# The head of an attention layer: which weight slices are split, in what order, and who loads x

## The chip, the cores and the metric

The kernel runs on all 8 cores of one Trainium2 chip; each core computes 512 of the 4096 output rows, with no traffic between cores. The metric is the device time of the slowest core, in microseconds: 238.82 is the median of three runs of the kernel before (238.47 to 238.96). Each core has TensorE (PE in the profile; its weight loads are PEld), VectorE (DVE), ScalarE (ACT), GpSimd (POOL), SyncE (SP, which issues DMAs here; SPq is its queue) and 16 DMA engines.

## The reference, cut to what matters

```python
def reference(x, adj, key, value, Wq, bq, Wk, bk, Wv, bv, Wm, bm):
    h = jnp.maximum(_layernorm(x, axis=-1), 0.0)
    q = h @ Wq.T + bq;  k = key @ Wk.T + bk;  v = value @ Wv.T + bv
    scores = jnp.einsum('nd,md->nm', q, k) / N ** 0.5
    s = scores * adj
    s = jnp.where(jnp.abs(s) < 1e-05, -1e9, s)
    return x + (softmax(s, axis=-1) @ v) @ Wm.T + bm
```

N is 4096 and D is 512; everything is float32. The kernel never forms k or v: it computes q, then K = q times Wk (512 rows by 512), multiplies that with the raw keys, and multiplies the probabilities with the raw values. Wv and Wm are folded into one 512x512 matrix M, the product of both, which is applied to the attention output at the end.

## The kernel before

Precision. A product in which both operands are "split" is three matmuls: an operand is written as a high part (a rounded copy of the reduced type, by ScalarE, `weight_to_hi`) and a low part (operand minus high part, by VectorE, `weight_to_lo`), and `three` multiplies high by high, high by low and low by high. An operand that is not split goes through PE in plain float32.

The head, which the change is about, stands in front of the score loops. All four weight matrices are cut into four slices of 128 rows (k = 0 to 3). M is accumulated slice by slice in four PSUM banks (`m_product(k)`, `solo` in the profile). Before, slices 0, 1 and 2 of Wm and Wv are used unsplit (`UNSPLIT = 3`): slice 0 in halves of 256 columns (L256), slices 1 and 2 as 128x512 products (L262), and slice 3 split (L243). Meanwhile VectorE takes statistics of x's four blocks of 128 rows (L552, L553), ScalarE takes the square root (L456), VectorE forms the reciprocal with a Newton step (L556 to L564), and both normalise two blocks each (L567, L459). PE transposes the blocks (L281), ScalarE and VectorE make h's parts with the relu (L468, L577), and PE computes q in `duo` banks with Wq's slices. q's parts (`turned`, L481, L592) times Wk's slices give K in the same `solo` banks that M had, so M's parts must have been taken out first (L473, and L540 with `m_parts`). A row that the biases add to all scores (`row_bc`, L594 to L599, then L306) is needed before the third slice of K. Then come 16 pairs of key blocks (the scores) and 16 of value blocks.

The order on each engine is the order in the code; there is no scheduler. Each engine waits on semaphores at the places named in the code. SyncE issues all loads: three for slice 0, x's first block, slice 1, x's other three blocks, the other slices, then the keys (`raw`) and the adjacency chunks. GpSimd only fills constants.

## Time and profile before

| | us |
|---|---|
| median of three runs | 238.82 (238.47 to 238.96) |
| the profiled execution, its own time | 238.33 |
| its span, first to last instruction, slowest core | 236.6 |
| spans of the eight cores | 235.6 to 236.6 |
| PE busy | 228.8 |
| VectorE busy | 193.0 |
| ScalarE busy | 137.4 |
| GpSimd busy | 1.8 |

The granted TensorE clock is 1.000 on every core. All times below are from the start of the span on core 7, the slowest one. PE's busy time is that of pipelined matmuls whose ends are modelled, so their starts are the better guide. A plain float32 matmul stands as two records.

### The profile page before, as it was taken

To read this page: it belongs to the slowest core of one execution; us is meant where nothing else is said; L and a number is where in the kernel's file an instruction comes from. 1 tells how busy PE (TensorE), PEld (TensorE's weight loads), DVE (VectorE), ACT (ScalarE), POOL (GpSimd) and SP (SyncE) were. 2 spreads that over 40 slices of the span, in tenths; PEclk is the share of its full clock that TensorE was granted. 3 is DMA by queue.
4 is the path that set the end of the run, shared out by engine and by line. 5 is a ranking of instruction groups with operands and counts; after the bars stand their busy time and mean duration, and the time that the engine had idled before them with its cause. 6 is when DMAs were issued, how large, how long until landed. Compare 5 with 4: busy or idle time off the path is not lost.

```text
span 236.6 us, 2732 instructions; the slowest of 8 cores (235.6 to 236.6 us)
## 1 busy us (share of the span) xinstructions
PE 228.8 (97%) x1008; PEld 185.9 (79%) x1008; DVE 193.0 (82%) x208; ACT 137.4 (58%) x153; POOL 1.8 (1%) x10
## 2 busy tenths in 40 slices
PE   4998999999999999999999999999999999999994
PEld 3656887888888888888888888888888878888884
DVE  0449979665989888889886969999997999997952
ACT  2069765628767777667699979757219854001300
POOL 3000000000000000000000000000000000000000
PEclk9999999999999999999999999999999999999999
DMA  5999992265756657493740222224322630000022
GB/s 148 304 310 322 221 320 108 90 155 150 226 152 208 183 175 226 137 265 98 241 166 22 91 90 89 89 91 152 116 93 86 163 106 0 0 0 0 3 89 89
DMA packets 10333, 32.95 MB, mean 139 GB/s; under 512 B 1232, under 2 KB 1872, under 8 KB 9296
## 3 DMA queue, kind: packets, MB, share of 16 engines
q1 hardware_dynamic: 10320, 32.78, 45.3%
q8 instruction: 8, 0.13, 0.2%
q14 instruction: 5, 0.04, 0.1%
HBM read 31.73 MB, written 1.05 MB: 139 GB/s over the span
## 4 chain that ended last, share of the span: by engine, by line
PE 84%; DVE 5%; DMA 3%; ACT 2%; issue 2%; SPq 1%; DVEq 0%; ACTq 0%
PE duo L243 53%; PE solo L243 30%; DMA rows<-x 3%; DVE parts L540 2%; DVE scores L658 2%; ACT rows L459 1%; SPq L186 1%; ACT L456 1%; DVE hq L540 1%; ACT hq L450 0%; DVE sums L673 0%; PE duo L306 0%; SPq L183 0%; DVE solo L684 0%; SPq L205 0%
## 5 line engine op out<-in xcount | busy, mean ns | idle before, releaser
L243 PE MATMUL duo<-hq,parts 128*128 128x512 f32 x480 | 112.3, 390 | 0.0
L243 PEld LDWEIGHTS duo<-hq,parts 128*128 128x128 f32 x480 | 90.0, 188 | 18.6
L243 PE MATMUL solo<-turned,parts 128*128 128x512 f32 x192 | 46.8, 392 | 0.0
L243 PEld LDWEIGHTS solo<-turned,parts 128*128 128x128 f32 x192 | 36.0, 188 | 8.1 <-issue 0.7
L540 DVE TENSOR_TENSOR parts<-raw,parts 128x1024 fp32r<-128x1024 f32 x32 | 38.9, 1217 | 0.0
L243 PE MATMUL solo<-hq,parts 128*128 128x512 f32 x144 | 35.6, 392 | 0.3 <-DVE solo L684 0.3
L423 ACT ACTIVATE parts<-raw 128x1024 fp32r<-128x1024 f32 x32 | 33.4, 1049 | 0.9 <-DMA raw<-stream 0.9
L243 PEld LDWEIGHTS solo<-hq,parts 128*128 128x128 f32 x144 | 26.8, 188 | 6.2 <-DVE solo L684 0.7
L624 DVE TENSOR_TENSOR scores<-duo,rows 128x1024 f32<-128x1024 f32 x16 | 19.6, 1224 | 11.6 <-PE duo L243 11.4
L428 ACT ACTIVATE duo<-row_bc 128x1024 f32<-128x1024 f32 x16 | 16.4, 1027 | 21.6 <-DVE scores L624 21.6
L440 ACT ACTIVATE scores<-scores 128x1024 f32<-128x1024 f32 x16 | 16.9, 1056 | 13.3 <-DVE scores L658 13.2
L639 DVE TENSOR_TENSOR lowest<-lowest,scores 128x1024 f32<-128x1024 f32 x16 | 19.5, 1221 | 0.3
L673 DVE TENSOR_TENSOR sums<-sums,scores 128x1024 f32<-128x1024 f32 x14 | 17.1, 1222 | 0.9
L630 DVE SCALAR_TENSOR_TENSOR scores<-scores 128x1024 f32<-128x1024 f32 x13 | 15.8, 1216 | 0.0
L436 ACT ACTIVATE scores<-scores,steep_bias 128x1024 f32<-128x1024 f32 x13 | 15.0, 1154 | 0.4
L434 ACT ACTIVATE scores<-scores 128x1024 f32<-128x1024 f32 x13 | 13.6, 1046 | 0.0
L243 PE MATMUL duo<-turned,parts 128*128 128x512 f32 x48 | 13.3, 389 | 0.0
L540 DVE TENSOR_TENSOR hq<-scores,hq 128x1024 fp32r<-128x1024 f32 x8 | 9.7, 1218 | 3.4 <-ACT hq L450 3.4
L658 DVE TENSOR_TENSOR scores<-scores,solo 128x1024 f32<-128x1024 f32 x10 | 12.1, 1213 | 0.2 <-PE solo L334 0.2
L528 ACT ACTIVATE turned<-solo 128x512 fp32r<-128x512 f32 x3 | 1.8, 599 | 18.1 <-PE solo L243 18.1
L540 DVE TENSOR_TENSOR turned<-scores,turned 128x1024 fp32r<-128x1024 f32 x8 | 9.7, 1218 | 1.9 <-ACT turned L450 1.9
L243 PEld LDWEIGHTS duo<-turned,parts 128*128 128x128 f32 x48 | 9.0, 188 | 1.9
(98 smaller groups left out, 167.8 us busy)
## 6 DMA issues: line engine op xcount, KB each, us to landing
raw<-stream SPq DMA_DIRECT2D x32, 512.0 KB, 3.7
rows<-adj_chunks SPq DMA_DIRECT2D x8, 1024.0 KB, 6.8
scores<-weights SPq DMA_DIRECT2D x14, 256.0 KB, 8.1
rows<-x SPq DMA_DIRECT2D x4, 256.0 KB, 6.7
rows<-x SPq DMA_DIRECT2D x1, 1024.0 KB, 8.2
out<-rows SPq DMA_DIRECT2D x3, 256.0 KB, 2.1
scores<-opening SPq DMA_DIRECT2D x2, 192.0 KB, 2.6
out_bias<-bm SPq DMA_DIRECT2D x1, 256.0 KB, 15.0
```

What stands on the lines that cost most here:

```text
L243: last = nc.tensor.matmul(to, w(a), m(b), start=start and n == 0, stop=stop and n == len(PARTS) - 1, skip_group_check=seeds)
L423: nc.scalar.activation(piece_part(s, 0), raw[:, s % RAW, :], ACT.Copy).then_inc(piece_hi, 1)
L428: nc.scalar.activation(duo[g % 2][:, :, :], both(row_bc[:, :]), ACT.Copy).then_inc(seeded, 1)
L434: nc.scalar.activation(steep_of(g), pair_of(g), ACT.Abs).then_inc(abs_done, 1)
L436: nc.scalar.activation(steep_of(g), steep_of(g), ACT.Relu, bias=steep_bias[:, :], scale=-STEEP).then_inc(steep, 1)
L440: nc.scalar.activation(pair_of(g), pair_of(g), ACT.Exp, scale=-1.0 / SCORE_DIV).then_inc(exped, 1)
L540: nc.vector.tensor_tensor(to, x, dt_hi.bitcast(F32), ALU.subtract).then_inc(lo_sem, 1)
L624: nc.vector.tensor_tensor(pair_of(g), duo[g % 2][:, :, :], rows[:, c % 2, 2 * (g % 2):2 * (g % 2) + 2, :], ALU.mult).then_inc(scored, 1)
L630: nc.vector.scalar_tensor_tensor(out=pair_of(g), in0=steep_of(g), scalar=PENALTY, in1=pair_of(g), op0=ALU.min, op1=ALU.subtract).then_inc( ...
L639: nc.vector.tensor_tensor(lowest[:, :, :], lowest[:, :, :], pair_of(g), ALU.min).then_inc(low_done, 1)
L658: nc.vector.tensor_tensor(pair_of(g), pair_of(g), both(bank(4 if first else 1)), ALU.subtract).then_inc(shifted, 1)
L673: nc.vector.tensor_tensor(sums[:, :, :], pair_of(0) if g == 1 else sums[:, :, :], pair_of(g), ALU.add).then_inc(summed, 1)
```

## The change

Eight things in the head; the score and value loops are untouched.

- Slices 1 and 2 of Wm and Wv are split too, so only slice 0 is unsplit.
- The low parts of slices 1 and 2 (four tiles of 128x512) are made by GpSimd, all others by VectorE. A new semaphore, `pool_lo`, counts them.
- PE's order: slice 0, slice 1, transposes, slice 2, q, slice 3, K. Before it was 0, 1, 2, transposes, 3, q, K.
- M's parts are taken out of PSUM behind q's parts, on ScalarE and on VectorE.
- Weights lie in DRAM two slices side by side, so one transfer of 4 KB a row brings two of them; x too, so two transfers bring it.
- x is issued by ScalarE; SyncE waits for x's first half before it issues slice 2 and what follows.
- ScalarE calls the square root once on a constant at the start.
- Slice 1's parts have their home in a slot of `parts` that Wk's first slices take later; `m_used` guards it and the slot of slice 2.

```diff
-UNSPLIT = 3
-OPENING = 768
+OPENING = 384
+HEAD = 2 * KC
...
-WEIGHT_SPLITS = [(i, k) for k in range(UNSPLIT, KC) for i in (WM, WV)] + [(i, k) for i in (WQ, WK) for k in range(KC)]
+WEIGHT_SPLITS = [(i, k) for k in (1, 2) for i in (WM, WV)] + [(WQ, k) for k in range(KC)]
+WEIGHT_SPLITS += [(i, 3) for i in (WM, WV)] + [(WK, k) for k in range(KC)]
+BY_POOL = 4
...
+        def head_piece(i, k):
+            return k if i in (WM, WV) else KC + 2 * (i - WQ) + k // 2
+        def home_of(n):
+            return scores[:, PAIRS + 2 * n:PAIRS + 2 * n + 2, :].rearrange("p a b -> p (a b)")
...
         def weight_part(i, part, k):
-            slot, at = (0, i) if i in (WM, WV) else ((1 if i == WQ else 3) + k // 2, k % 2)
+            slot, at = ((3 if k == 1 else 0), i) if i in (WM, WV) else ((1 if i == WQ else 3) + k // 2, k % 2)
...
         def weight_ready(eng, i, k):
             eng.wait_ge(weight_hi, ORDER[i, k])
-            eng.wait_ge(weight_lo, ORDER[i, k])
+            if ORDER[i, k] <= BY_POOL:
+                eng.wait_ge(pool_lo, ORDER[i, k])
+            else:
+                eng.wait_ge(weight_lo, ORDER[i, k] - BY_POOL)
...
             def _(sp):
+                def load_weights(n):
+                    sp.dma_start(home_of(n), weights[bass.ts(n - 1, P), :]).then_inc(head_in[n], 16)
...
-                load_x(0)
-                load_weight(WM, 1)
-                load_weight(WV, 1)
-                for t in range(1, T):
-                    load_x(t)
...
+                sp.dma_start(home_of(0)[:, 0:OPENING], opening).then_inc(opening_in, 16)
+                sp.dma_start(home_of(0)[:, OPENING:2 * D], opening_rest).then_inc(head_in[0], 16)
+                load_weights(1)
+                sp.wait_ge(x_in[0], 16)
+                load_weights(2)
+                load_weights(head_piece(WQ, 0))
+                load_weights(head_piece(WQ, 2))
+                load_weights(3)
+                load_weights(head_piece(WK, 0))
+                load_weights(head_piece(WK, 2))
...
             def _(pe):
-                for k in range(KC - 1):
-                    m_product(k)
+                m_product(0)
+                m_product(1)
...
-                m_product(KC - 1)
+                m_product(2)
...
+                m_product(3)
...
             def _(act):
                 def weight_to_hi(i, k):
-                    act.wait_ge(head_in[i][k], 16)
+                    act.wait_ge(head_in[head_piece(i, k)], 16)
+                    if i == WK and k < 2:
+                        act.wait_ge(m_used, 1)
+                    elif i in (WM, WV) and k == KC - 1:
+                        act.wait_ge(m_used, 2)
...
+                act.wait_ge(eps_ready, 1)
+                nc.scalar.activation(std[:, 0:1], eps_bias[:, :], ACT.Sqrt).then_inc(root_there, 1)
+                for n in range(T // 2):
+                    act.dma_start(rows[:, 0, 2 * n:2 * n + 2, :].rearrange("p t d -> p (t d)"),
+                                  x[bass.ts(n, P), :]).then_inc(x_in[n], 16)
...
             def _(pool):
+                nc.gpsimd.memset(eps_bias[:, :], EPS).then_inc(eps_ready, 1)
...
+                for k in (1, 2):
+                    for i in (WM, WV):
+                        pool.wait_ge(weight_hi, ORDER[i, k])
+                        nc.gpsimd.tensor_tensor(weight_part(i, 1, k), raw_weight(i, k), weight_part(i, 0, k).bitcast(F32),
+                                                ALU.subtract).then_inc(pool_lo, 1)
```

PE around the transposes, before. `solo<-scores` with 128x512 are the plain products of slice 2 (slice 1's four stand ahead of them), `duo<-ident,rows` the transposes, `solo<-parts` the split slice 3.

```order
L262 MATMUL solo<-scores 128x512 [waits head_in1_2,head_in0_2]
L262 MATMUL solo<-scores 128x512 x3
L281 MATMUL duo<-ident,rows 128x128 [waits normed,ident_ready]
L281 MATMUL duo<-ident,rows 128x128 x3
L281 MATMUL duo<-ident,rows 128x128 [waits normed_too]
L281 MATMUL duo<-ident,rows 128x128 x3
L281 MATMUL duo<-ident,rows 128x128 [waits normed]
L281 MATMUL duo<-ident,rows 128x128 x3
L281 MATMUL duo<-ident,rows 128x128 [waits normed_too]
L281 MATMUL duo<-ident,rows 128x128 x3
L243 MATMUL solo<-parts 128x512 [waits weight_hi,weight_lo]
L243 MATMUL solo<-parts 128x512 x11
```

PE at the same place, after (the name `solo<-parts` is now slice 1 ahead of the transposes and slice 2 behind them):

```order
L251 MATMUL solo<-parts 128x512 [waits weight_hi,pool_lo]
L251 MATMUL solo<-parts 128x512 x11
L287 MATMUL duo<-ident,rows 128x128 [waits normed,ident_ready]
L287 MATMUL duo<-ident,rows 128x128 x3
L287 MATMUL duo<-ident,rows 128x128 [waits normed_too]
L287 MATMUL duo<-ident,rows 128x128 x3
L287 MATMUL duo<-ident,rows 128x128 [waits normed]
L287 MATMUL duo<-ident,rows 128x128 x3
L287 MATMUL duo<-ident,rows 128x128 [waits normed_too]
L287 MATMUL duo<-ident,rows 128x128 x3
L251 MATMUL solo<-parts 128x512 [waits weight_hi,pool_lo]
L251 MATMUL solo<-parts 128x512 x11
```

One split slice has come in front of the transposes in place of the two plain ones, and slice 2 now stands where slice 3 stood.

PE between q and K, before. `duo<-hq,parts` is q's last slice, `solo<-turned,parts` is K.

```order
L243 MATMUL duo<-hq,parts 128x512 [waits h_hi,h_lo,weight_lo,weight_hi]
L243 MATMUL duo<-hq,parts 128x512 x11
L243 MATMUL solo<-turned,parts 128x512 [waits q_lo,q_hi,m_lo,weight_lo,weight_hi]
L243 MATMUL solo<-turned,parts 128x512 x2
L243 MATMUL solo<-turned,parts 128x512 [waits m_lo]
```

The same place, after:

```order
L251 MATMUL duo<-hq,parts 128x512 [waits h_hi,h_lo,weight_lo,weight_hi]
L251 MATMUL duo<-hq,parts 128x512 x11
L251 MATMUL solo<-parts 128x512 [waits weight_hi,weight_lo]
L251 MATMUL solo<-parts 128x512 x11
L251 MATMUL solo<-turned,parts 128x512 [waits q_lo,q_hi,m_lo,weight_lo,weight_hi]
L251 MATMUL solo<-turned,parts 128x512 x2
L251 MATMUL solo<-turned,parts 128x512 [waits m_lo]
```

Slice 3 of M has come between them, and K's first group waits for M's low parts as it did before.

ScalarE's start, before: `parts<-scores` are high parts of weights, `rows<-rows` the normalisation.

```order
L453 ACT_TABLE_LOAD
L453 ACTIVATE ones_hi<-ones 128x128 [waits ones_ready]
L456 ACT_TABLE_LOAD [waits var_ready]
L456 ACTIVATE std<-mean_var,eps_bias 128x4 [waits eps_ready]
L459 ACTIVATE rows<-rows,newton,rstd 128x512 [waits rstd_ready]
L459 ACTIVATE rows<-rows,newton,rstd 128x512
L403 ACTIVATE parts<-scores 128x512 [waits head_in0_3]
L403 ACTIVATE parts<-scores 128x512 [waits head_in1_3]
L403 ACTIVATE parts<-scores 128x512 [waits head_in2_0]
L403 ACTIVATE parts<-scores 128x512 [waits head_in2_1]
```

ScalarE's start, after:

```order
L468 ACT_TABLE_LOAD
L468 ACTIVATE std<-eps_bias 128x1 [waits eps_ready]
L470 DMA rows<-x 128x1024 x2
L473 ACTIVATE ones_hi<-ones 128x128 [waits ones_ready]
L417 ACTIVATE parts<-scores 128x512 [waits head_in1] x2
L478 ACTIVATE std<-mean_var,eps_bias 128x4 [waits var_ready,root_there]
L481 ACTIVATE rows<-rows,newton,rstd 128x512 [waits rstd_ready]
L481 ACTIVATE rows<-rows,newton,rstd 128x512
L417 ACTIVATE parts<-scores 128x512 [waits head_in2] x2
L417 ACTIVATE parts<-scores 128x512 [waits head_in4] x2
```

The table load stands alone at the start, x's two transfers and slice 1's high parts have come ahead of the square root, and slice 2 stands where slice 3 stood.

## Rows read from the trace of the kernel before

**Rows 1.** Page: busy time by engine, and the chain by engine.
```profile
PE 228.8 (97%) x1008; PEld 185.9 (79%) x1008; DVE 193.0 (82%) x208; ACT 137.4 (58%) x153; POOL 1.8 (1%) x10
...
PE 84%; DVE 5%; DMA 3%; ACT 2%; issue 2%; SPq 1%; DVEq 0%; ACTq 0%
```

**Rows 2.** Chain of waits, in order: start us, us, what.
```profile
4.46 7.59 DMA rows<-x
...
13.07 1.28 ACT L456
15.70 1.52 ACT rows L459 x2
17.77 1.30 DVE parts L540 x2
19.21 3.01 PE solo L243 x12
22.22 10.88 PE duo L243 x48
33.10 5.54 PE solo L243 x24
...
44.98 19.04 PE duo L243 x84
```

**Rows 3.** Timeline, PE and its weight loads: start us, us, engine, line.
```profile
3.48 5.86 PE L256 MATMUL solo<-scores 128*128 128x256 f32 x16 [3.48 <-DMA scores<-opening]
...
9.18 7.40 PE L262 MATMUL solo<-scores 128*128 128x512 f32 x16
...
12.88 0.30 PEld L262 LDWEIGHTS solo<-scores 128*128 128x128 f32 x2 [0.94 <-DMA scores<-weights]
...
16.42 1.91 PE L281 MATMUL duo<-ident,rows 128*128 128x128 f32 x16
```

**Rows 4.** Timeline, SyncE's issues.
```profile
3.52 1.38 SPq L186 DMA_DIRECT2D rows<-x  x3
```

**Rows 5.** Windows: length, busy (count) by engine, clock, DMA share, GB/s.
```profile
0.00:5.00 5.00, 1.51 (x4) 1.25 (x5) 0.00 (x0) 1.59 (x2) 1.80 (x10) 1.00 0.49 121
4.00:5.00 1.00, 1.00 (x4) 0.75 (x3) 0.00 (x0) 0.00 (x0) 0.00 (x0) 1.00 0.38 137
5.00:10.00 5.00, 5.00 (x16) 3.75 (x15) 0.88 (x2) 0.00 (x0) 0.00 (x0) 1.00 0.95 281
8.00:9.00 1.00, 1.00 (x7) 0.84 (x5) 0.05 (x1) 0.00 (x0) 0.00 (x0) 1.00 1.00 297
10.00:12.00 2.00, 2.00 (x6) 0.95 (x5) 1.63 (x4) 0.00 (x0) 0.00 (x0) 1.00 1.02 364
```

**Rows 6.** Timeline: VectorE and ScalarE in the head.
```profile
10.15 0.69 DVE L552 BATCH_NORM_STATS2 bn<-rows 128x6 f32<-128x512 f32 x1 [2.10 <-DMA rows<-x]
...
11.67 0.18 DVE L553 BATCH_NORM_AGGREGATE mean_var<-bn 128x2 f32<-128x6 f32 x1
...
14.36 0.30 ACT L456 ACTIVATE std<-mean_var,eps_bias 128x4 f32<-128x4 f32 x1
...
17.12 2.18 ACT L403 ACTIVATE parts<-scores 128x512 fp32r<-128x512 f32 x4
...
17.77 1.89 DVE L540 TENSOR_TENSOR parts<-scores,parts 128x512 fp32r<-128x512 f32 x3 [1.20 <-ACT parts L403]
```

**Rows 7.** Groups of instructions, GpSimd alone.
```profile
L820 POOL MEMSET lowest<- 128x1024 f32 x1 | 1.0, 951 | 0.0
L816 POOL TENSOR_SCALAR_AFFINE_SELECT ident<-ident 128x128 f32<-128x128 f32 x1 | 0.3, 292 | 0.2 <-POOL ident L814 0.2
L813 POOL MEMSET ones<- 128x128 f32 x1 | 0.2, 204 | 0.3 <-POOLq L847 0.3
```

**Rows 8.** Timeline: VectorE behind q.
```profile
31.88 2.73 DVE L592 SCALAR_TENSOR_TENSOR turned<-duo,vecs,turned 128x512 fp32r<-128x512 f32 x4 [1.64 <-ACT turned L481]
...
35.36 2.32 DVE L596 SCALAR_TENSOR_TENSOR row_bc<-duo,vecs,row_bc 128x512 f32<-128x512 f32 x3
```

More of the change, by code:

```diff
@@ L833 @@
     stream = np.concatenate([keys, values], axis=0)
[L834 removed]
+    slices = lambda a: np.asarray(a).reshape(-1, P, D)
+    beside = lambda blocks: np.concatenate([np.concatenate(two, axis=1) for two in zip(blocks[0::2], blocks[1::2])], axis=0)
+    wm, wv = slices(np.asarray(L0_gnn_Wm).T), slices(L0_gnn_Wv)
+    weights = beside([s for k in range(1, KC) for s in (wm[k], wv[k])] + list(slices(np.asarray(L0_gnn_Wq).T)) + list(slices(L0_gnn_Wk)))
     vecs = np.stack([np.asarray(v).reshape(KC, P).T for v in (L0_gnn_bq, L0_gnn_bk, L0_gnn_bv)], axis=1).reshape(P, 3 * KC)
[L836 to L838 removed]
+    opening = np.concatenate([wm[0][:, 0:D // 2], wv[0][:, 0:P]], axis=1)
+    opening_rest = np.concatenate([wm[0][:, D // 2:], wv[0][:, P:]], axis=1)
     x, adj = np.asarray(x), np.asarray(adj)
@@ L843 @@
         chunks = adj[mine].reshape(ROWS, C, SUBS, P).transpose(1, 3, 2, 0).reshape(C * P, SUBS * ROWS)
-        arrays = {"x": x[mine], "opening": opening, "opening_rest": wv[:, 2 * P:], "weights": weights, "stream": stream, "adj_chunks": chunks, "vecs_in": vecs,
+        arrays = {"x": beside(slices(x[mine])), "opening": opening, "opening_rest": opening_rest, "weights": weights, "stream": stream, "adj_chunks": chunks, "vecs_in": vecs,
                   "bm": np.asarray(L0_gnn_bm)}
```

92 lines of the change are left out of this document (37 added, 55 removed).

## The prediction

> **What bounds the kernel now.** Read the engine shares first, then the chain. TensorE (PE) is busy 97% of the span, and 84% of the chain that ended last is PE [rows 1]; the reader is to see that nothing but matmuls sets the end over most of the span. The chain in order of time shows where this begins. Until 22 us it runs through other things: x's transfer until 12.07, statistics, a table load with the square root, ScalarE's normalisations, two low parts on VectorE, then the twelve matmuls of slice 3 of M. From 19.21 on PE goes from M's slice 3 (19.21) to q (22.22), to K (33.10) and to the scores (44.98) with no wait between them [rows 2]. So the head decides by one number only: when PE enters the stretch without gaps, and how much work stands from there to the scores. Before, it enters at 19.21, with slice 3 of M (3.01), q (10.88) and K behind it. I count each change against that point.
>
> PE's own head is close beside this chain. Slice 0 runs from 3.48, slices 1 and 2 in plain float32 from 9.18 to about 16.4, with a wait of 0.94 for slice 2's weights, and the 16 transposes from 16.42 take 1.91 [rows 3]. Had x been there earlier, before could have used little of it. The change has to mend both sides.
>
> **Split slices on PE.** A plain float32 product of 128x512 is two records; eight such products (slices 1 and 2) fill 7.40 less the wait of 0.94 that lies inside, or 6.5 to 6.9, about 0.84 each [rows 3]. A split one is three matmuls at 10.88/48 = 0.227, so 0.68 [rows 2]. Eight times the difference is 1.3 to 1.4 less PE work. But this work was in front of the transposes, beside the wait for x. In the new order slice 1 alone stands before the transposes; slice 2 stands between them and q, and slice 3 between q and K. From the transposes on PE has two slices where it had one: 12 x 0.227 = 2.72 **more** behind the point where the gaps end. Everything turns on whether slice 2 starts 2.72 before 19.21, at 16.49. If it starts at S, the end moves by S + 2.72 - 19.21.
>
> **When x is there.** Before, SyncE issues two pieces of the opening, its rest, x's first block, two weight slices and x's other three, the last of them by 4.90 [rows 4]; that is 0.52 + 0.26 + 0.52 + 0.79 = 2.10 MB up to the last x, which is in at 12.07. The new program has the same 2.10 MB (opening 0.52, slice 1 0.52, x 1.05) in front of its last x. The DMA queues were short of work in one place: 137 GB/s from 4 to 5 us at a share of 0.38, against 281 as the mean from 5 to 10 and 364 from 10 to 12 [rows 5]. Five issues where there were nine, from two engines, can fill that hole: one microsecond at 300 instead of 137 is 0.16 MB, half a microsecond. x's last half then lands at 11.0 if the rate stays 281, and 9.3 if it is like that of 10 to 12 (2.10 MB / 364 = 5.8, from about 1.7, plus 1.8 between moving that byte and the end of the wait for it: before, 0.60 MB had moved by 5, 2.01 by 10, so 2.10 by 10.2, and x was in at 12.07). Bounds: 12.07 (nothing gained) and 8.8. I take 10.0, between the two rates. Behind slice 1 SyncE waits for x's first half, so nothing else shares the engines until then; slice 2 comes some 2 us after that, by 12, before ScalarE asks for it. Slice 1 was in by 9.18 before, when PE took it without a wait [rows 3]; it now stands in front of the same or fewer bytes but shares with x: 8.5 to 10.5, I take 9.3.
>
> The Trainium skill (DMA: Bandwidth & Descriptors, Issuing engines are not separate DMA queues) says that DMAs of several engines run on the same 16 DMA engines, and that another issuer saves only issue time. By that rule alone x would land at 12.07 less the hole; if instead ScalarE's queue took more than its half, x would land before 9.3. The shares from 5 to 12, near 1 [rows 5], agree with the rule, and no run here shows two issuers at once.
>
> **The chain from x to the normalised rows.** x lands in halves, so after the second VectorE has two blocks to do: 10.15 to 11.85 before, 1.70 [rows 6], instead of 0.9 for one (the last x is in at 12.07 and the table load begins at 13.07): +0.8. The table load of 1.28 [rows 2] goes from here, since the square root is called once at the start and the copies after it kept the table before. Square root 0.30, about 0.1 to start, then 1.04 to ScalarE's first row and 1.52 for two. With x at 10.0: statistics 11.7, root 12.1, rows 13.1 to 14.65, against 17.22. This chain gains 2.6. ScalarE's two high parts of slice 1 (0.545 each, four in 2.18 [rows 6]) lie at 9.4 to 10.5, in front of the root and beside the wait.
>
> **GpSimd's low parts.** No row has a two-input operation on GpSimd. What it has: a memset of 128x128 takes 0.20 and of 128x1024 0.95, so 0.8 ns an element for one stream and 0.10 fixed; affine_select with a read and a write takes 0.29 for 128, 1.5 ns an element [rows 7]. One more stream by the same step is 2.2 ns: 512 x 2.2 + 0.10 = 1.2 us, the value I take. Bounds: 0.63, what VectorE pays (three in 1.89 [rows 6]), and 1.8, two affine_selects of that size; sharing with VectorE falls within it. The instruction sits behind nothing but small memsets; behind it on GpSimd are only the memsets for the scores at 45 us.
>
> **The sum.** Slice 1: weights 9.3, first high part done 10.0, low parts 10.05 to 11.25 to 12.45, matmuls 12.55 to 15.3. Transposes 15.4 to 17.3 (rows would be ready by 14.65, so slice 1 holds them up by about a microsecond). Slice 2: high parts 15.1 and 15.65, low parts 15.2 to 16.4 to 17.6, so PE begins at S = 17.7. VectorE and ScalarE meanwhile do h and Wq (h ready from about 18.5), and q starts behind slice 2 with no gap. 17.7 + 2.72 - 19.21 = **+1.2 us**. Note that even with free low parts the transposes end at 17.3 in this picture unless slice 1's weights come sooner: two floors, GpSimd twice and PE's queue.
>
> **Behind q.** Before, q ends at 33.10 [rows 2], VectorE's q parts at 34.61, and the row for K's third slice at 37.68 [rows 8], needed 5.54 after q's end. Now four M parts come between: VectorE ends them 2.5 later (0.63 each), at q's end + 4.1, and the row at q's end + 7.1; PE needs them from + 2.7, one each 0.68, and the row at + 8.2. K's first group wants M's first low part at + 2.72, done at + 2.2. Slack 0.5 and 1.0: cost nil. If that cover goes, PE waits a few tenths. Piece 1 is split later, with 10 us to spare. The reload of x at the end in wider rows is behind scores and not on the chain: nil.
>
> Own time: 238.33 for a span of 236.6 (1.7 around it); 238.33 + 1.2 = 239.5. The median of the three runs shown is 0.49 above the profiled one, so against it the forecast is 238.82 + 1.2 = **240.0**.
>
> **Rivals.**
> Early x and a quick GpSimd (faster). x at 8.8, slice 1 at 8.5, low part 0.63: rows until 13.45; slice 1 10.6 to 13.35; transposes to 15.35; S = 15.45; -1.0, 237.8. For it: the hole in the DMA row and the gone table load. Against: it needs both bounds at once, or a queue order that favours slice 1.
> A draw. x at 9.0, slice 1 at 8.8, low part 0.87: matmuls 11.4 to 14.15, transposes to 16.15, S = 16.2; -0.3, 238.5. Within 0.2% (0.48), which a measurement of this kernel can't tell from no change.
> The clock falls (slower). In slice 0 PE has 4 records of 256 columns from 4 to 5 us, and 7 from 8 to 9, with a granted clock of 1.00 in both rows [rows 5]: the early pace is that of 1.2 GHz, the later one of 2.4. It rose with PE busy, and the longest idle after that was the 0.94. The new program leaves PE idle from slice 0's end (about 9.7) to 12.55, and again between slices 1 and 2 but for transposes. If the pace halves there, slice 1 takes 5.4, ends at 18.0, transposes 20.0, S = 20.1: +3.6, 242.4, more if slice 2 is slow too. It decides from the point where slice 1's low parts are over 2 us behind slice 0. Against: 2.9 is no long gap, and in before the transposes and a wait of 0.88 in front of slice 3 cost no pace.
> The Trainium skill (TensorE: Matmul & The Clock Gate, Part 4: PE-mode transpose) says that transposes don't count as busy for the clock; by it, slice 2 after 2.4 us of transposes and waiting is the place in danger. The trace shows 2.8 us of the same kind before slice 3 (16.4 to 19.2) and full pace behind it.
>
> **Chances.** Forecast with its own range of +0.5 to +2.5 (239.3 to 241.3): 0.48. Early and quick: 0.20. Draw: 0.18. Clock: 0.10. The M parts or the row late behind q, up to +2: 0.04. Some of the early case and of the draw lie on each other's side: faster 0.22, within 0.2% 0.20, slower 0.58. The range, 237.7 to 241.9, takes in the early case to its end and leaves out most of the clock's.
>
> **What would show it.** The first statistics pair ends near 9.5 and the second near 11.7; one table load at the start; four GpSimd subtractions of about 1.2; slice 1's matmuls at 12.5; the transposes straight behind them; a wait for GpSimd of a few tenths in front of slice 2; slice 2 at 17.7 and q at 20.4; no wait between q, slice 3 and K; scores at 46.2 instead of 44.98. The forecast is wrong if slice 2 starts before 16.9, or if PE's matmuls there show half their pace.

## The result, and the profile after

The changed kernel takes 242.82 us in the median of six runs (242.54 to 245.06), against 238.82 (238.47 to 238.96) for the kernel before. The ratio is 1.019 (95% interval 1.015 to 1.023): 1.9% slower. Some executions of several kernels, the kernel before among them, showed a mean clock of 0.82 to 0.89 on cores of one die and took 259 to 274 us; they are in no figure of this document. The profiled execution took 242.71, with a span of 240.9 on core 7, the slowest; the other cores have 239.3 to 240.7. Every core's mean granted clock is 1.00 in that execution.

The page after; its first line answers to [rows 1]:

```profile
PE 228.7 (95%) x1016; PEld 188.1 (78%) x1016; DVE 194.3 (81%) x208; ACT 138.8 (58%) x157; POOL 7.2 (3%) x14
...
q10 hardware_dynamic: 288, 1.05, 1.8%
...
PE 84%; DVE 6%; DMA 4%; issue 2%; ACT 2%; POOLq 1%; POOL 1%; DVEq 0%; ACTq 0%
```

PE is as busy as before (228.7 against 228.8) in a longer span, so the time was lost in waits. The q10 line is new: a hardware queue, its packets, MB and share. Before, one queue carried all the loads; now x's 1.05 MB travels in a second one.

The chain of waits after, in order of time (start us, us, what), beside [rows 2]:

```profile
14.41 1.05 DVE newton L580
...
18.20 1.27 POOL parts L845
...
21.29 2.97 PE solo L251 x12
24.26 10.88 PE duo L251 x48
35.14 8.16 PE solo L251 x36
...
49.65 19.04 PE duo L251 x84
```

The gaps on PE end at 21.29, with slice 2. From there to the scores there is no wait; each row starts where the one above it ends. The scores start at 49.65 instead of 44.98, 4.67 later. By the prediction's own identity, 21.29 + 2.72 - 19.21 = 4.80. Everything is decided ahead of 21.29. Two things on that chain stand out: a Newton step on VectorE with 1.05 us, and GpSimd's low parts. The timeline of core 7 shows both (start us, us, engine, line, operation; in brackets the idle time before and what ended it):

```profile
4.07 1.22 PE L265 MATMUL solo<-scores 128*128 128x256 f32 x2 [4.07 <-DMA scores<-opening]
...
8.29 6.13 PE L265 MATMUL solo<-scores 128*128 128x256 f32 x14 [3.00 <-DMA scores<-opening_rest]
...
12.06 0.69 DVE L575 BATCH_NORM_STATS2 bn<-rows 128x6 f32<-128x512 f32 x1 [3.21 <-DMA rows<-x]
12.23 1.15 ACT L417 ACTIVATE parts<-scores 128x512 fp32r<-128x512 f32 x2 [9.80 <-DMA scores<-weights]
...
12.94 2.48 POOL L845 TENSOR_TENSOR parts<-scores,parts 128x512 fp32r<-128x512 f32 x2 [11.30 <-ACT parts L417]
...
14.41 1.04 DVE L580 SCALAR_TENSOR_TENSOR newton<-mean_var,rstd 128x4 f32<-128x4 f32 x1
15.48 0.16 DVE L582 SCALAR_TENSOR_TENSOR newton<-newton,rstd 128x4 f32<-128x4 f32 x1
...
15.57 3.01 PE L251 MATMUL solo<-parts 128*128 128x512 f32 x12 [1.15 <-POOL parts L845]
...
17.50 2.18 ACT L417 ACTIVATE parts<-scores 128x512 fp32r<-128x512 f32 x4
...
18.20 2.95 POOL L845 TENSOR_TENSOR parts<-scores,parts 128x512 fp32r<-128x512 f32 x2 [2.77 <-ACT parts L417]
...
21.29 2.97 PE L251 MATMUL solo<-parts 128*128 128x512 f32 x12 [0.96 <-POOL parts L845]
```

The reader is to see three things. Two records of slice 0 run at 4.07, and then PE waits 3.00, until 8.29, for the opening's rest. Slice 0 ends at 14.42 where it ended at 9.34 before, 5.1 later: 0.6 from the later start, 3.0 from this wait, and 1.5 because its records go slower (the fourteen behind the wait take 0.44 each, where the sixteen before took 0.37). Slice 1's weights are there at 12.23. And the Newton step at 14.41, on 128x4 elements, takes 1.04 where the next one takes 0.16: it ends at 15.45, when GpSimd's second low part ends (12.94 + 2.48 = 15.42).

The windows of core 7, as in [rows 5], show what the transfers did:

```profile
0.00:5.00 5.00, 0.93 (x2) 0.50 (x2) 0.00 (x0) 1.68 (x3) 0.88 (x8) 1.00 0.52 124
4.00:5.00 1.00, 0.93 (x2) 0.50 (x2) 0.00 (x0) 0.00 (x0) 0.00 (x0) 1.00 0.78 210
5.00:10.00 5.00, 2.00 (x5) 1.44 (x5) 1.64 (x4) 0.00 (x0) 0.00 (x0) 1.00 0.97 255
```

The hole from 4 to 5 us did fill (210 GB/s for 137). But the next five microseconds moved 255 GB/s instead of 281, so by 10 us 0.62 + 1.28 = 1.90 MB had come, against 0.60 + 1.41 = 2.01 before.

Core 7 has the latest S (the start of slice 2). Core 7 and all cores, against what was predicted:

| | predicted | core 7 | all cores |
|---|---|---|---|
| opening's rest in use | not late | 8.29 | 7.09 to 8.56 |
| slice 1's weights | 9.3 (8.5 to 10.5) | 12.23 | 10.68 to 12.23 |
| x's last half | 10.0 (8.8 to 12.07) | 12.06 | 9.59 to 12.06 |
| slice 1's matmuls | 12.55 | 15.57 | 14.03 to 15.57 |
| slice 2's matmuls, S | 17.7 | 21.29 | 19.55 to 21.29 |

### The profile page after: what moved, and what is told of

Same layout as the page of the kernel before. It is cut to its first block, busy times and chain, and to the rows that moved or that the text cites. A ratio compares the mean times of both kernels' runs of the same rounds, so it can differ in the third digit from the quotient of the medians.

```text
span 240.9 us, 2752 instructions; the slowest of 8 cores (239.3 to 240.9 us)
## 1 busy us (share of the span) xinstructions
PE 228.7 (95%) x1016; PEld 188.1 (78%) x1016; DVE 194.3 (81%) x208; ACT 138.8 (58%) x157; POOL 7.2 (3%) x14
## 3 DMA queue, kind: packets, MB, share of 16 engines
q10 hardware_dynamic: 288, 1.05, 1.8%
HBM read 31.73 MB, written 1.05 MB: 136 GB/s over the span
## 4 chain that ended last, share of the span: by engine, by line
PE 84%; DVE 6%; DMA 4%; issue 2%; ACT 2%; POOLq 1%; POOL 1%; DVEq 0%; ACTq 0%
PE duo L251 52%; PE solo L251 31%; DMA rows<-x 4%; DVE scores L680 2%; DVE parts L563 1%; POOLq L192 1%; ACT rows L481 1%; DVE bn L575 1%; POOL parts L845 1%; DVE hq L563 0%; ACT hq L464 0%; DVE newton L580 0%; DVE sums L695 0%; PE duo L315 0%; DVE solo L706 0%
## 5 line engine op out<-in xcount | busy, mean ns | idle before, releaser
L646 DVE TENSOR_TENSOR scores<-duo,rows 128x1024 f32<-128x1024 f32 x16 | 19.6, 1224 | 11.6 <-PE duo L251 11.4
L417 ACT ACTIVATE parts<-scores 128x512 fp32r<-128x512 f32 x14 | 7.7, 623 | 11.0 <-DMA scores<-weights 9.8
L265 PE MATMUL solo<-scores 128*128 128x256 f32 x16 | 7.4, 641 | 7.1 <-DMA scores<-opening 4.1
L680 DVE TENSOR_TENSOR scores<-scores,solo 128x1024 f32<-128x1024 f32 x10 | 12.2, 1219 | 0.2 <-PE solo L343 0.2
```

Of the source, the lines that this page charges most:

```text
L646: nc.vector.tensor_tensor(pair_of(g), duo[g % 2][:, :, :], rows[:, c % 2, 2 * (g % 2):2 * (g % 2) + 2, :], ALU.mult).then_inc(scored, 1)
L680: nc.vector.tensor_tensor(pair_of(g), pair_of(g), both(bank(4 if first else 1)), ALU.subtract).then_inc(shifted, 1)
```

## The experiments

Two theories were put up. One: GpSimd is the cost, by its own duration and by what it does to VectorE. The other: the two queues are the cost, since the order in which the bytes arrive is no longer the program's. Each experiment below is a few edits of the kernel after or before, and each ratio is to the kernel before on the same chip.

### GpSimd or VectorE

Kernel after, with the low parts of slices 1 and 2 on VectorE: those of slice 1 ahead of its Newton steps, those of slice 2 behind the rows it normalises:

```diff
+                weight_to_lo(WM, 1)
+                weight_to_lo(WV, 1)
...
+                weight_to_lo(WM, 2)
+                weight_to_lo(WV, 2)
...
-                        nc.gpsimd.tensor_tensor(weight_part(i, 1, k), raw_weight(i, k), weight_part(i, 0, k).bitcast(F32),
-                                                ALU.subtract).then_inc(pool_lo, 1)
```

> The changed kernel with one thing undone: VectorE, not GpSimd, makes the four low parts of slices 1 and 2 (slice 1's behind the statistics, slice 2's behind the normalisation). Theory A (GpSimd's 1.24 a tile and the blocking between it and VectorE are a large part of the loss): slice 1's matmuls start 1.9 after its weights are there instead of 3.4, the second Newton instruction is back at 0.16, slice 2 starts at the end of the transposes, 1.6 to 2.2 earlier; the run is 240.6 to 241.3. Theory B (the loss is the late weights and the new order alone): slice 2 moves by less than 0.5 and the run stays at 242.3 or more.

Measured: 241.03 (240.41 to 241.49), ratio 1.010 (1.007 to 1.012), so faster than the kernel after by 1.7 us (medians, each against its own before) to 2.3 (profiled executions, 240.41 for 242.71). Core 7 of this kernel has nearly the same arrival of slice 1 as after:

```profile
12.07 1.15 ACT L414 ACTIVATE parts<-scores 128x512 fp32r<-128x512 f32 x2 [9.64 <-DMA scores<-weights]
...
12.77 1.26 DVE L560 TENSOR_TENSOR parts<-scores,parts 128x512 fp32r<-128x512 f32 x2
...
14.15 0.16 DVE L579 SCALAR_TENSOR_TENSOR newton<-mean_var,rstd 128x4 f32<-128x4 f32 x1
14.18 3.21 PE L248 MATMUL solo<-parts 128*128 128x512 f32 x12
...
18.89 3.01 PE L248 MATMUL solo<-parts 128*128 128x512 f32 x12
```

Two low parts take 1.26 here and 2.48 there, the Newton step 0.16 for 1.04, and slice 2 starts at 18.89 with no wait. S is 2.40 earlier, of which 0.16 is the earlier arrival; the rest, 2.2, is GpSimd on this path. It is not the whole loss: the kernel is still 1% slower than before. And slice 0, late as in after (it ends at 14.62 on core 7), is now what slice 1 follows: on cores 2, 6 and 7 slice 1's matmuls start right behind it, without a wait.

Does the long Newton step come from GpSimd? The kernel before, with three subtractions added on GpSimd at the end of the statistics; their result is not used, and nothing else that matters here is changed:

```diff
+                pool.wait_ge(var_ready, T)
+                nc.gpsimd.tensor_tensor(scores[:, 8, :], lowest[:, 0, :], lowest[:, 1, :], ALU.subtract)
+                nc.gpsimd.tensor_tensor(scores[:, 9, :], lowest[:, 0, :], lowest[:, 1, :], ALU.subtract)
+                nc.gpsimd.tensor_tensor(scores[:, 10, :], lowest[:, 0, :], lowest[:, 1, :], ALU.subtract).then_inc(pool_set, 1)
```

> The kernel before, with three GpSimd subtractions of 128x512 with two inputs in scratch tiles that nothing reads, started when the statistics are done, so they run beside the square root, Newton's steps and the normalisation. Theory A (a VectorE instruction with two SBUF inputs waits until the running GpSimd instruction ends, and the other way round): at least one of Newton's steps takes about 1 us instead of 0.16, the normalised rows come 1 to 2.5 later, slice 3 starts as much later, some 240 to 241. Rival (Newton's long step in the changed kernel had another cause): all steps stay at 0.16 and the time at 238.8.

Measured: 239.88 in one run, beside 238.55 for before. The timeline of its core 1:

```profile
14.59 1.26 POOL L824 TENSOR_TENSOR scores<-lowest 128x512 f32<-128x512 f32 x1
...
15.13 0.74 DVE L557 SCALAR_TENSOR_TENSOR newton<-mean_var,rstd 128x4 f32<-128x4 f32 x1
...
15.81 1.26 POOL L825 TENSOR_TENSOR scores<-lowest 128x512 f32<-128x512 f32 x1
...
15.90 1.19 DVE L559 SCALAR_TENSOR_TENSOR newton<-newton,rstd 128x4 f32<-128x4 f32 x1
17.12 0.16 DVE L561 SCALAR_TENSOR_TENSOR rstd<-newton,rstd 128x4 f32<-128x4 f32 x1
```

The first Newton step ends at 15.87, with GpSimd's second subtraction (15.85); the next at 17.09, with its third (17.07). The one behind it takes 0.16. The reciprocal at 14.92, which has one input, takes its 0.18 beside GpSimd. All eight cores show the same pair, 0.74 and 1.19. So the cost is a wait until the other engine's instruction ends, not a share.

The same with three memsets of 128x1024 in place of the subtractions:

```diff
+                nc.gpsimd.memset(scores[:, 8:10, :], 0.0)
+                nc.gpsimd.memset(scores[:, 10:12, :], 0.0)
+                nc.gpsimd.memset(scores[:, 12:14, :], 0.0).then_inc(pool_set, 1)
```

> The same place in the kernel before, but GpSimd runs three memsets of 128x1024 (0.95 each, no input) instead of the subtractions. Theory A, narrow form (only GpSimd instructions that read block VectorE): Newton's steps stay at 0.16, 238.8. Wide form (any GpSimd instruction blocks it): one step of up to 0.9, about 239.5 to 240.5.

Measured: 238.81 in one run. A memset runs from 15.03 for 0.95, and the Newton step inside it is as short as ever:

```profile
15.03 0.95 POOL L825 MEMSET scores<- 128x1024 f32 x1
15.05 0.16 DVE L557 SCALAR_TENSOR_TENSOR newton<-mean_var,rstd 128x4 f32<-128x4 f32 x1
...
15.25 0.16 DVE L559 SCALAR_TENSOR_TENSOR newton<-newton,rstd 128x4 f32<-128x4 f32 x1
```

What holds VectorE up is a GpSimd subtraction, which reads two tiles, and not a memset, which only writes; no run has a GpSimd instruction with one input at this place. And it does so only where VectorE's own instruction has two inputs in SBUF: the statistics blocks (0.69 and 0.66) and the relu with its operand in PSUM (three in 1.89) keep their time beside GpSimd. It goes the other way too: in the kernel after GpSimd's second pair took 2.95 for 2.48, beside one low part on VectorE that took 0.83 for 0.63. The Trainium skill (SBUF — State Buffer, Who interferes with whom) says that a VectorE instruction with two SBUF inputs contends with a GpSimd instruction that reads SBUF, not with one that only writes it, and calls the port pair that the two share "an exclusive lock". By that rule, the trace agrees: 1.19 beside the subtraction, 0.16 beside the memset.

### One queue or two

Kernel after, with x issued by SyncE behind slice 1, and no wait for x's first half; GpSimd's part is left:

```diff
-                sp.wait_ge(x_in[0], 16)
+                for n in range(T // 2):
+                    sp.dma_start(rows[:, 0, 2 * n:2 * n + 2, :].rearrange("p t d -> p (t d)"),
+                                 x[bass.ts(n, P), :]).then_inc(x_in[n], 16)
...
-                for n in range(T // 2):
-                    act.dma_start(rows[:, 0, 2 * n:2 * n + 2, :].rearrange("p t d -> p (t d)"),
-                                  x[bass.ts(n, P), :]).then_inc(x_in[n], 16)
```

> The changed kernel with x issued by SyncE again, behind slice 1 (wide transfers kept, no wait for x in front of slice 2); GpSimd keeps its low parts. Theory A (two queues shared the 16 DMA engines, so the opening's rest and slice 1 came late): the opening's rest is there by 5.5 instead of 8.3, slice 1 by 9.5 instead of 10.7 to 12.2, x's last half no later than 12; slice 1's matmuls start near 12.7; GpSimd is done before Newton's steps, which take 0.16 each; slice 2 starts about 1.0 earlier, 241.6 to 242.0. Rival (arrival times follow the bytes, whoever issues): nothing arrives over 0.5 earlier, 242.8.

Measured: 243.84 (243.72 to 244.05), ratio 1.022 (1.020 to 1.023). It is not faster than after, against the expectation; its median is a microsecond longer, but the intervals of the two ratios overlap. Its slowest core, 0:

```profile
5.58 6.03 PE L266 MATMUL solo<-scores 128*128 128x256 f32 x14 [0.63 <-DMA scores<-opening_rest]
...
9.35 1.15 ACT L418 ACTIVATE parts<-scores 128x512 fp32r<-128x512 f32 x2 [6.92 <-DMA scores<-weights]
...
10.61 0.69 DVE L573 BATCH_NORM_STATS2 bn<-rows 128x6 f32<-128x512 f32 x1 [10.61 <-DMA rows<-x]
...
20.55 4.57 PE L252 MATMUL solo<-parts 128*128 128x512 f32 x12 [2.71 <-POOL parts L843]
```

and one window of the same core, inside slice 2 (columns as in [rows 5]):

```profile
22.00:23.00 1.00, 1.00 (x4) 0.71 (x3) 1.00 (x2) 0.00 (x0) 0.00 (x0) 0.50 0.96 328
```

The transfers did what the theory said: the rest is in use by 5.58 and slice 1 at 9.35 (7.65 to 9.35 over the cores), some 3 us earlier than in after, and where the prediction had put it. x's first half comes with its second, at 9.2 to 10.6, and VectorE then has four blocks of statistics in a row, to 13.9. S is 20.55, still bound by GpSimd. And a second loss appears: slice 2 takes 4.57 instead of 2.97, with a granted clock (the third number from the right in the window) of 0.50 from 22 to 23, the 1.2 GHz level. PE had waited 2.71 before it, with the transposes ahead. Six cores had this wait (2.70 or 2.71); slice 2 lost its pace on three of them, 0, 3 and 6. On cores 5 and 7 it was slice 1 that took 4.5, after waits of 2.22 and 2.40.

Both undone: low parts of slice 1 on VectorE between x's two halves, those of slice 2 behind the rows, and x by SyncE behind slice 1:

```diff
+                    if t == T // 2:
+                        weight_to_lo(WM, 1)
+                        weight_to_lo(WV, 1)
```

> Both undone: VectorE makes the low parts (slice 1's between x's halves), SyncE issues x behind slice 1. What is left of the change is the order of the slices on PE, the split slices, the wide transfers and the early square root. Theory A: slice 1 from about 11.3, transposes to about 17.1, slice 2 at 17.7, so +1.2 against the kernel before, 239.8 to 240.4. Theory B (the order of the slices alone costs what was lost): 241.5 or more.

Measured: 242.04 (241.26 to 242.40), ratio 1.014 (1.011 to 1.016); 239.8 to 240.4 had been expected, so this too missed. Core 1, the slowest:

```profile
12.24 1.26 DVE L558 TENSOR_TENSOR parts<-scores,parts 128x512 fp32r<-128x512 f32 x2
13.64 4.58 PE L249 MATMUL solo<-parts 128*128 128x512 f32 x12 [4.30 <-DVE parts L558]
```

The weights are there at 8.21, but the low parts stand behind x's first half in VectorE's order, and that comes at 10.62. PE is idle for 4.30, and the slice takes 4.58. So slice 1 first in one queue means x late, and what VectorE does in between is nothing.

A third order, x's first half ahead of slice 1 and its second behind, all by SyncE, low parts as in the last kernel:

```diff
+                load_x(0)
                 load_weights(1)
...
-                sp.wait_ge(x_in[0], 16)
+                load_x(1)
```

> The changed kernel with VectorE's low parts and one queue, now in the order opening, rest, x's first half, slice 1, x's second half, slice 2. It is the picture on which the forecast stood: rest by 5.5, x's first half at 8, slice 1 at 9.5 to 10.5, x's second half by 12, low parts of slice 1 on VectorE between the halves. Theory A (the forecast's identity held and its arrival times and GpSimd's part failed): slice 2 starts at 18.0 to 18.6, the end moves by that + 2.72 - 19.21, so +1.5 to +2.1: 240.2 to 240.8. Rival (the order of the slices costs more than 2.72): 241.5 or more.

Measured: 241.06 in the median of four runs (240.43 to 241.33), ratio 1.010 (1.008 to 1.012). Expected were 240.2 to 240.8, so the profiled run (240.43) lies in it and the median just above. Core 0, which kept its clock:

```profile
9.90 1.15 ACT L418 ACTIVATE parts<-scores 128x512 fp32r<-128x512 f32 x2 [7.47 <-DMA scores<-weights]
...
12.01 2.96 PE L252 MATMUL solo<-parts 128*128 128x512 f32 x12 [2.52 <-DVE parts L561]
...
15.64 1.94 PE L288 MATMUL duo<-ident,rows 128*128 128x128 f32 x16 [0.67 <-DVE rows L591]
...
18.59 2.97 PE L252 MATMUL solo<-parts 128*128 128x512 f32 x12 [1.01 <-DVE parts L561]
```

This is the best of the new order that was found, level with the kernel of the first experiment. Slice 1 starts 3.3 us earlier than on the same core of after (15.28), but the transposes wait for the rows, and slice 2 waits a microsecond for its parts, whose high halves stand behind the rows on ScalarE. S is 18.2 to 18.8 over the cores. The prediction's break-even was 16.49.

The arrivals are thus shown to depend on the queue, but one queue by itself gained no time on the new order: the ratios are 1.019 for after and 1.022 with one queue, and with VectorE's low parts 1.010 with two queues and 1.014 or 1.010 with one. Each one-queue order makes something else late. With slice 1 first (7.3 to 9.4 over the cores of three kernels), x's first half comes at 9.2 to 10.6. With x's first half first (7.6 to 9.0), slice 1 comes at 9.7 to 10.3.

The queue by itself: the kernel before, with x's four narrow blocks issued by ScalarE, nothing else:

```diff
-                load_x(0)
...
-                for t in range(1, T):
-                    load_x(t)
...
+                for t in range(T):
+                    act.dma_start(rows[:, 0, t, :], x[bass.ts(t, P), :]).then_inc(x_in[t], 16)
```

> The kernel before with x's four blocks issued by ScalarE at its start, everything else by SyncE in the old order; transfers as narrow as before. Theory A (the two queues share the 16 DMA engines from the first byte, so what stands in front on SyncE's queue comes later): the opening's rest is there at 7 to 8 instead of 5.3, slice 0 ends 2 to 3 later, x's last block is no earlier than 11; PE's plain slices end later than 16.4, the run is 240 to 242. Rival (the changed kernel's late rest comes from the wide transfers): the rest is there by 5.5, 238.8.

Measured: 240.47 in one run, beside 238.55. Core 5:

```profile
5.06 0.69 DVE L551 BATCH_NORM_STATS2 bn<-rows 128x6 f32<-128x512 f32 x1 [5.06 <-DMA rows<-x]
...
8.22 4.99 PE L253 MATMUL solo<-scores 128*128 128x256 f32 x14 [2.10 <-DMA scores<-opening]
...
13.05 7.03 PE L259 MATMUL solo<-scores 128*128 128x512 f32 x16
```

Beside the same core of before, x's first block comes at 5.06 instead of 7.24, and the pieces PE wants come later: the opening's second piece at 8.22, with a wait of 2.10 that before did not have, and the plain slices begin at 13.05 instead of 9.96. So a second queue makes the opening late even with narrow rows. Two queues take from the same engines from the first byte on, and x pushes back what should be first. The Trainium skill (DMA: Bandwidth & Descriptors, Queues, rings and completion order) says that each DMA engine goes round the queues that have work, packet by packet. By that rule, the trace agrees: x gains 2.2 us here, and the opening loses what the wait shows.

### The clock

The kernel with both undone, and ten products of constants on PE between slice 0 and slice 1, whose result is not used:

```diff
+                pe.wait_ge(ones_ready, 1)
+                for n in range(10):
+                    nc.tensor.matmul(bank(n % 4)[:, 0:P], ones[:, :], ones[:, :], start=True, stop=True)
```

> The run with both undone (VectorE's low parts, x by SyncE behind slice 1), with ten matmuls of a constant tile by itself added on PE between slice 0 and slice 1, into banks that the transposes overwrite; nothing reads them. Theory C (slice 1 took 4.58 instead of 3.0 on four cores because PE had stood idle for 2.2 to 4.3 and its clock had fallen): with 2.1 of the idle filled, slice 1 takes 3.0 on all cores, the granted clock stays at 1.00, and the run is 1.0 to 1.6 faster than that one: 240.4 to 241.0. Rival (the slow slice comes from elsewhere, such as the operands' arrival): 242.0 and slice 1 at 4.5 on some cores.

Measured: 241.43 (241.27 to 243.18), ratio 1.013 (1.009 to 1.017); 240.4 to 241.0 had been expected. The pace was kept on six cores and lost on cores 0 and 7, where the slice took 4.58 and 4.59. The time did not move (the ratio without the filler is 1.014). The filler (2.39 us) shortened the last idle stretch, to 1.83 and 2.13 on those two and to 1.59 or less on the others.

Taken over the 24 cores of the three kernels with low parts between x's halves, slice 1 took 4.6 instead of 3.0 on seven. PE's wait ahead of it there was 1.83, 1.89, 2.13, 2.21, 2.29, 2.37 and 4.30. But seven other cores waited 1.85 to 2.98 and kept their pace. The ten with 1.59 or less all kept it. In the kernel after, four cores waited 1.83 to 2.16 ahead of slice 1 and kept it too. So a wait of about two microseconds here is a chance of losing 1.6, and the wait's length alone doesn't decide it.

### The parts one by one on the kernel before

The early square root alone:

```diff
+                act.wait_ge(eps_ready, 1)
+                nc.scalar.activation(std[:, 0:1], eps_bias[:, :], ACT.Sqrt).then_inc(root_there, 1)
...
-                act.wait_ge(eps_ready, 1)
+                act.wait_ge(root_there, 1)
```

> The kernel before with one part of the change alone: the square root is called on a constant at the start, so its table is loaded there. Theory A: the normalised rows come 1.28 earlier, but the transposes still wait for PE's plain slice 2 until 16.4; ScalarE has slice 3's high parts earlier, so the wait of 0.88 in front of slice 3 goes: 238.0 (-0.8). Rival: the table is loaded again anyway, or the wait has another end: 238.8.

Measured: 237.79 (237.51 to 238.73, ten runs), ratio 0.9965 (0.9954 to 0.9977). It is faster than both kernels. The chain of its slowest core no longer has x in it:

```profile
3.04 7.08 DMA scores<-weights
10.25 7.10 PE solo L262 x16
17.36 1.75 PE duo L281 x16
19.11 2.78 PE solo L243 x12
```

The rows are ready at 16.3, PE reaches the transposes at 17.2 from its own queue, and slice 3 follows at 18.86 with no wait. PE's head is now the bound, as the first section of the prediction says it would be.

If PE's head is the bound, slice 1's weights ahead of x could help. On the last kernel:

```diff
-                load_x(0)
...
-                for t in range(1, T):
+                for t in range(T):
```

> The kernel before with the early square root, and slice 1 of the weights issued ahead of x's first block. With the root early the normalised rows wait over 2 us for PE, which stands at slices 1 and 2; on some cores PE waits for slice 1 until 10.2. Theory: slice 1 is there by 9, slice 2 no later than 12.9, x's last block at 12 as before; the head gains 0.3 to 0.8 on the late cores over the early root alone: 237.0 to 237.6. Rival (x's blocks, all later by one place, bring the statistics behind PE): 237.8 or more.

Measured: ratio 1.003 (1.000 to 1.006): no gain, and 0.65% behind the early root alone. Seven cores have spans of 234.9 to 236.0, no longer than with the early root (235.2 to 236.2); core 7 is the one that sets the time. There PE goes on to slice 1 at 10.21 without a wait, but x's first block comes at 10.19 for 7.2, and slice 2's weights cost a wait of 0.47; the transposes start at 17.79.

Wide transfers alone, on the kernel with the early root, one queue (opening, rest, x's half, slice 1, x's half):

```diff
+                sp.dma_start(home_of(0)[:, 0:OPENING], opening).then_inc(opening_in, 16)
+                sp.dma_start(home_of(0)[:, OPENING:2 * D], opening_rest).then_inc(head_in[0], 16)
...
+                load_weights(1)
+                load_x(1)
+                for n in range(2, HEAD):
+                    load_weights(n)
```

> The kernel before with the early square root and the changed kernel's layout: transfers of 4 KB a row for weights and x, all by SyncE in the order opening, rest, x's first half, slice 1, x's second half, slice 2. Theory: wide rows move no faster than narrow ones where the engines are full, so arrival follows the bytes in front: slice 1 comes 0.3 to 0.8 later than with the early root alone, the rest of the head is the same; 237.8 to 238.4. Rival (wide transfers fill the hole between 3.5 and 4.8 us): everything is there 0.5 earlier, 237.0 to 237.5.

Measured: ratio 1.002 (1.000 to 1.004), profiled 239.06, where 237.8 to 238.4 had been expected. So the wide layout in this order costs 1.3 against the early root alone. On its core 6:

```profile
5.51 6.28 PE L257 MATMUL solo<-scores 128*128 128x256 f32 x14 [0.51 <-DMA scores<-opening_rest]
...
11.31 0.69 DVE L554 BATCH_NORM_STATS2 bn<-rows 128x6 f32<-128x512 f32 x1 [1.09 <-DMA rows<-x]
...
18.50 1.91 PE L281 MATMUL duo<-ident,rows 128*128 128x128 f32 x16
```

and one window of the same core, inside slice 0 (columns as in [rows 5]):

```profile
8.00:9.00 1.00, 1.00 (x4) 0.82 (x3) 0.49 (x1) 0.00 (x0) 0.00 (x0) 1.00 0.95 324
```

x's last half is there at 11.31 (10.98 to 11.78 over the cores), but slice 0 ends at 11.8 instead of 9.3, after a later start and a wait of 0.51 for its rest, which is now 320 KB; the plain slices begin at 11.63, and PE's head sets S. Slice 0's matmuls themselves take longer too: there are 4 records in the microsecond from 8 to 9, where before had 7 [rows 5], and 4 still from 10 to 11. They keep the early pace to slice 0's end, as in after (4 from 12 to 13 on its core 7). The granted clock reads 1.00 in all these windows, so why the pace does not rise is not settled.

The order alone: slice 3 of M behind q, M's parts behind q's, everything else as with the early root:

```diff
-                m_product(KC - 1)
...
+                m_product(KC - 1)
```

> The kernel before with the early square root and slice 3 of M moved behind q, M's parts behind q's; slices 0 to 2 stay plain, loads stay narrow. It measures the order alone. Theory (work moved behind the transposes counts in full, less what PE no longer waits): q starts about 20.5, when h is ready, instead of 21.9, and slice 3's 2.72 stands behind it: +1.3 over the early root alone, 239.0 to 239.3; no wait between q, slice 3 and K. Rival (slice 3 beside h's preparation was no cover, PE fills either way): 237.8.

Measured: ratio 1.003 (1.002 to 1.004), profiled 239.99; 239.0 to 239.3 had been expected. Against the early root alone that is 0.67%, or 1.6 us. Core 3:

```profile
17.80 1.91 PE L281 MATMUL duo<-ident,rows 128*128 128x128 f32 x16
20.99 3.39 PE L243 MATMUL duo<-hq,parts 128*128 128x512 f32 x13 [1.29 <-ACT hq L467]
```

Slice 3 had covered the time in which h is made. Without a slice there q waits 1.29 for it, on all eight cores alike. The moved matmuls are not fewer; they are only later.

### One line for all of them

S is the start of the last slice of M ahead of q, on the slowest core or one that shares its span; 2.72 is added where a slice stands behind q, 1.57 where slice 2 itself ran at half pace.

| kernel, core | S | by the identity | span against 236.6 |
|---|---|---|---|
| after, 7 | 21.29 | +4.80 | +4.3 |
| low parts on VectorE, 7 | 18.89 | +2.40 | +2.0 |
| one queue, 0 | 20.55 | +5.63 | +5.3 |
| both, 1 | 20.05 | +3.56 | +3.5 |
| x's half first, 3 | 18.84 | +2.35 | +2.0 |
| before with the early root, 1 | 18.86 | -0.35 | -0.4 |
| before with GpSimd's subtractions, 1 | 21.03 | +1.82 | +1.5 |
| before with x by ScalarE, 5 | 21.58 | +2.37 | +2.1 |
| wide transfers, 6 | 20.16 | +0.95 | +0.7 |
| both and filler, 3 | 20.05 | +3.56 | +3.1 |
| before with GpSimd's memsets, 1 | 19.80 | +0.59 | +0.4 |
| weights first, 7 | 19.46 | +0.25 | -0.1 |

The identity gives every span within 0.5. The kernel with slice 3 behind q has no such S; its q starts at 20.99 on core 3 instead of 22.05, and with 2.72 behind that makes +1.66, for a span 1.6 longer. And the fifth row beside the sixth answers where the split's saving went: S is the same, 18.84 and 18.86. On core 3 of the fifth row slice 1 ran at half pace, but the other seven cores have 18.2 to 18.8, and the old order with the early root 18.2 to 18.9. Where the new order did better, on three cores of the first experiment (17.4 to 17.5), the slowest core still had 18.89. So on the core that sets the time the new order reaches the stretch without gaps no sooner than the old one, and has 2.72 more behind it.

## Why the prediction missed

The direction was right and the time was not: 240.0 was forecast, with a range to 241.9, and 242.8 came. Step by step:

- **The identity** held: +4.80 by it, +4.67 at the scores. The break-even of 16.49 was the right question.
- **No wait behind q** held. VectorE ended the four M parts 4.25 after q (4.1 predicted) and the row at 42.31, ahead of the matmul that needs it at 43.14, a slack of 0.8 for 1.0.
- **GpSimd's 1.2 for a low part** held: 1.24.
- **When x is there, slice 1** is the step that failed by most: 9.3 taken, 12.23 on core 7 and 10.68 at the earliest, outside its bounds of 8.5 to 10.5. Those were taken from [rows 3], where slice 1 shares one queue with one block of x. The sum asked how many bytes are ahead and at what rate; it should have asked in which order two queues deliver. With one queue and slice 1 ahead of x 7.3 to 9.4 were measured, but then x was late: its first half alone came at 9.2 to 10.6. The pair that the sum needs, slice 1 at 9.3 and x's last half at 10.0, was seen on no core of any kernel. The filled hole gave nothing either: more in the fifth microsecond, fewer in the next five.
- **The opening's rest** was not in the sum at all. It became 320 KB and shared with x, and slice 0 ended 5.1 us late. On core 7 it stayed just covered, since slice 0 ended at 14.4 and the low parts at 15.4; with VectorE's low parts it was next, on three cores of the first experiment.
- **x's last half** at 10.0 was within its bounds, at the late end on the slowest core (12.06). Its working has a slip: at 281 GB/s the half microsecond gained gives 11.5 and not 11.0, and the 9.3 takes 364 GB/s from 1.7 us on, where the first five microseconds of before had a mean of 121 [rows 5]. In one queue x's last half was seen at 10.98 to 11.78 (wide transfers).
- **Sharing with VectorE falls within it** is the second step that failed. GpSimd's subtractions and VectorE's two-input instructions exclude each other for a whole instruction: 0.9 us on the Newton step, so rows at 17.60 and slice 2's high parts at 17.50, and 0.5 on slice 2's low parts. In the prediction slice 1's matmuls and the transposes hid the rows; here both chains came late together.
- **The rival "the clock falls"** had a real mechanism, but not in the profiled execution of after, where the clock was 1.00 and PE's waits before the two slices were 1.15 and 0.96 on core 7 (up to 2.16 and 0.96 over the cores). The late rest had moved slice 0 up to slice 1, so that PE had no long wait there. A slice at half pace took 4.5 to 4.6 in the other kernels, not 5.4. Slice 2 behind the transposes, which the prediction called the place in danger, lost its pace on three cores of the one-queue kernel. In two of the six runs the mean clock of two or three cores was 0.986 to 0.993 and the time 244.2 and 245.1; they have no trace here, so that a slice ran at half pace in them is inferred from the other kernels. Its point of decision, "over 2 us behind slice 0", did not hold: 1.83 lost the pace on one core, 2.98 kept it on another.
- **Early x and quick GpSimd, and the draw**, needed slice 1's matmuls at 11.4 or sooner. Even the kernel with neither fault does not reach that: its matmuls start at 11.8 to 12.4 and its S is 18.2 or more.

Summed on core 7: weights late 2.93; from weights to slice 1's matmuls 3.34 for 3.25; from there to S 5.72 for 5.15. Together 3.6, which is 21.29 less 17.7.

What stays open: what decides the fall of the pace between two cores with the same wait; why slice 0 keeps its early pace to its end in some kernels; and how much of the 2.2 us that GpSimd costs is its duration and how much the exclusion, since both went in one experiment. An estimate for that, from core 7's rows: with the Newton step 0.88 shorter and the second pair at 2.48, slice 2's low parts would end at 19.8, and PE's own queue would set S at 20.1 (transposes from 18.42, slice 2 1.66 behind their start, as from 17.23 to 18.89 in the first experiment). The exclusion would then be some 1.2 of the 2.2, and the duration 1.0.

## What to carry to other kernels

A split or a faster form pays only if it moves the point from which the bottleneck engine runs without gaps; work moved behind that point is paid in full, so compute the break-even for that point first, and look at what the moved work used to cover. Do not put a load on a second queue to hurry it: in these runs it arrived earlier only at the cost of what the first queue was meant to bring first. And a GpSimd subtraction beside VectorE can hold a short two-input step of the critical chain until it ends, here for up to a microsecond; the one part of this change worth keeping is the square root called early, which takes its table load of 1.28 out of the chain for 0.35% of the time.

## What the runs showed of the hardware that was not expected

- A VectorE instruction of 0.16 us (128x4, two inputs in SBUF) took up to 1.19 beside a GpSimd subtraction of 128x512 (1.26), and nothing extra beside a memset of 128x1024 (0.95).
- With x in a second queue, the opening's rest was in use at 7.1 to 8.6 instead of 4.7 to 5.8, and slice 1 at 10.7 to 12.2 instead of 7.3 to 9.4 with slice 1 ahead of x in one queue. On core 7 the mean over 5 to 10 us fell from 281 to 255 GB/s.
- After idle stretches of 1.83 to 4.30 us, PE's next twelve matmuls took 4.6 us instead of 3.0 on seven of fourteen cores; in the kernel after it took none of the four cores with 1.83 to 2.16. The granted clock is 0.50 where a window lies inside such a slice, the 1.2 GHz level.
- On core 7 of after and core 6 of the kernel with wide transfers, the last fourteen records of slice 0 took 0.44 and 0.45 us each, with 4 in the microsecond where before had 7; the granted clock reads 1.00 in all these windows.
